# Local attention with products cut into 64x64 halves, all second-bank copies on ScalarE, and a new order on every engine

## The chip, the cores and the metric

One core of a Trainium2 chip runs the whole program. The metric is device time in microseconds (us), from the start to the end of one execution. Of the core's engines these appear below: TensorE (PE in the rows, its weight loads PEld), VectorE (DVE), ScalarE (ACT), GpSimd (POOL) and the queue of SyncE (SP), which issues the transfers.

## The reference, cut to what matters

The input is 16 images of 56x56 tokens with 32 channels. Three blocks follow each other: local attention with an MLP, global attention, and a mixture of experts. The change lies in the first, in which every 7x7 window of tokens attends to itself:

```python
h = _ln(x, norm1_g, norm1_b)                       # first normalization
h = jnp.roll(h, (SHIFT, SHIFT), (1, 2))            # cut into 7x7 windows, L = 49
qkv = h @ qkv_w.T + qkv_b                          # 4 heads of 8 channels
scores = jnp.einsum('nhqd,nhkd->nhqk', q, k) / jnp.sqrt(jnp.float32(hd)) + bias[None]
attn = jax.nn.softmax(scores, axis=-1)
o = jnp.einsum('nhqk,nhkd->nhqd', attn, v)
o = o @ out_w.T + out_b
h2 = _ln(o, norm2_g, norm2_b)                      # second normalization
y = jax.nn.gelu(h2 @ mlp_w1.T + mlp_b1, approximate=False) @ mlp_w2.T + mlp_b2
```

The sum x + y then goes through a third normalization, which begins the global attention.

## The kernel before

Four images lie side by side on the 128 partitions (4 x 32 channels). One **step** of the local attention is one row of windows of such a group: 7 image rows, 392 tokens in the free dimension, 8 windows in each image. There are 32 steps (`CHUNKS`). Within a step the 8 windows go through the softmax in four **units** of two windows, u = 0 to 3.

Each engine runs a loop over k, written out by hand, whose body is a software pipeline: in iteration k step k is in its third normalization, step k+1 in its second normalization and its MLP, step k+2 in the softmax, and step k+3 in its first normalization and its projections. Nothing but this written order and the semaphores decides what runs when; an engine that waits at a semaphore holds all that stands behind it.

For one unit: `scores` (PE, L1433) writes 4 heads of 2 windows of 4 images, `bias` (DVE, L1059) adds the relative bias, `maxima` (DVE, L1066) and `subtract` (POOL, L549) follow, `exponentials` (ACT, L702), `sums` with a reciprocal (DVE, L1074 and L1077), `probabilities` (POOL, L554), then `transposes` (PE, L1452) into two PSUM banks, which `probs_a` (ACT, L706) and `probs_b` copy out, `values` (PE, L1443), `values_copy` (DVE, L1087), `weighted_values` (PE, L1464) and a small copy `weighted_copy` (ACT, L719). `probs_b` is on ACT for units 1 and 3 (L712) and on DVE for units 0 and 2 (L1081).

For one step: a normalization is a centring product (`center_window` L1488, `out_projection` L1471 with the centring folded into its weights, `center_sum` L1494), a square on ACT (L681, L684, L686), a product with the matrix of means (`variance`, PE, L1426), a logarithm on ACT (`log_of`, L690), an exponential of half its negative (`rstd`, ACT, L694) and a product on DVE (`normalize`, L1096 to L1102). Queries and keys are `project_queries` (L1498) and `project_keys` (L1502), their copies `queries` (ACT, L726) and `keys` (DVE, L1107, four in a row). The MLP is `hidden_pair` (L1477, twice), `gelu` (ACT, L732, two pairs) and `mlp_out` (L1483, two pairs); `skip_connection` (DVE, L1115) adds the input.

The weight matrices of all products on 128 partitions are block diagonal, with one 32x32 block for each image. ScalarE's functions come from a table that has to hold the function asked for. The line `log_and_exp()` (L698) asks by name for the table that has both the logarithm and the exponential; where an activation needs a function that the table in place lacks, as GELU does, a load is put ahead of it, and carries that activation's line.

## Time and profile before

| | us |
|---|---|
| median of 3 runs | 2939.28 |
| lowest and highest | 2938.89, 2942.86 |
| the profiled execution | 2942.22 |
| its span, first to last instruction | 2940.4 |

The profiled execution is 0.1% above the median. Its span leaves out 1.8 us around the instructions. The steps of the local attention fill the time from some 90 to some 800 us; the rest, setup ahead of it and global attention and experts behind it, is not touched by the change. A busy share in the profile is an average over stages with different limits, so the rows below are taken from the steady part of the local attention, 300 to 600 or 700 us.

### The profile page before, as it was taken

How to read it: one execution, taken by the hardware profiler on the slowest of the kernel's cores; microseconds unless marked ns; L12 is line 12 of the kernel's file. 1: busy time of each engine (PE TensorE's matmuls, PEld its weight loads, DVE VectorE, ACT ScalarE, POOL GpSimd, SP SyncE). 2: the span in 40 equal slices, each digit the busy share in tenths (PEclk: the TensorE clock that was granted, in tenths of full speed). 3: DMA queues.
4: the chain of work that ended last, by engine and by line, in shares of the span. 5: the costliest groups of instructions: out<-in, count | busy, mean ns of one | idle time of the engine just before them, and what ended most of it. 6: DMA issues, size and time to landing. Idle time of an engine off the chain costs nothing.

```text
span 2940.4 us, 60075 instructions
## 1 busy us (share of the span) xinstructions
PE 2772.5 (94%) x24969; PEld 1303.0 (44%) x24969; DVE 2328.4 (79%) x3036; ACT 2038.4 (69%) x3841; POOL 614.5 (21%) x493
## 2 busy tenths in 40 slices
PE   2799999999788999999999999999999999999987
PEld 2455555555352344344343443434434344344346
DVE  6799999999568787877877878778788787787843
ACT  2477787877654777777777777777777777777762
POOL 0365656566400110101101101011010010110100
PEclk7799999999998999999999999999999999999997
DMA  3000000000183011010110100101101011010003
GB/s 95 1 24 18 19 24 19 24 18 24 36 313 76 1 23 23 1 23 1 23 23 1 23 19 5 23 1 23 23 1 23 1 23 23 1 23 1 1 1 89
DMA packets 93923, 82.13 MB, mean 28 GB/s; under 512 B 62452, under 2 KB 83541, under 8 KB 92629
## 3 DMA queue, kind: packets, MB, share of 16 engines
q1 hardware_dynamic: 92085, 78.26, 10.2%
q8 instruction: 197, 3.23, 0.5%
q14 instruction: 73, 0.60, 0.1%
q10 hardware_dynamic: 1568, 0.04, 0.0%
HBM read 39.57 MB, written 32.11 MB: 24 GB/s over the span
## 4 chain that ended last, share of the span: by engine, by line
PE 77%; DVE 15%; ACT 3%; issue 3%; DMA 2%; ACTq 1%; POOLq 0%; SPq 0%; POOL 0%; DVEq 0%
PE ps L1627 21%; PE ps L1599 20%; PE ps L1651 19%; DVE arena L1066 3%; PE ps L1661 3%; DVE arena L1107 3%; PE ps L1433 2%; DVE arena L1059 2%; DVE arena L1074 2%; PE ps L1611 2%; DVE arena L1087 2%; ACT arena L841 1%; PE ps L1706 1%; PE ps L1452 1%; DMA arena<-in_x 1%
## 5 line engine op out<-in xcount | busy, mean ns | idle before, releaser
L1221 DVE TENSOR_REDUCE arena<-ps 128x2 f32<-128x896 f32 (+1 forms) x1408 | 1455.9, 1078 | 367.0 <-PE ps L1599 366.6
L861 ACT ACTIVATE arena<-ps 128x512 f32<-128x512 f32 (+1 forms) x2464 | 1271.3, 602 | 353.6 <-PE ps L1627 339.1
L1627 PE MATMUL ps<-arena 97*128 97x512 f16 (+1 forms) x2800 | 819.1, 356 | 9.5 <-ACT arena L861 1.2
L1599 PE MATMUL ps<-arena 96*128 96x448 f16 x2800 | 772.7, 358 | 10.8 <-DVE arena L1211 8.2
L1651 PE MATMUL ps<-arena 128*32 128x512 f32 (+2 forms) x7328 | 667.1, 457 | 0.7 <-DVE arena L1243 0.7
L1627 PEld LDWEIGHTS ps<-arena 97*128 97x128 f16 (+1 forms) x2800 | 251.9, 99 | 438.3 <-ACT arena L861 170.7
L1651 PEld LDWEIGHTS ps<-arena 128*32 128x32 f32 x7328 | 236.1, 109 | 408.8 <-ACT arena L861 194.0
L609 POOL TENSOR_TENSOR tok<-arena,tok 128x128 f32<-128x128 f32 (+1 forms) x112 | 47.4, 423 | 1556.7 <-DVE arena L1243 1556.7
L1599 PEld LDWEIGHTS ps<-arena 96*128 96x128 f16 x2800 | 225.1, 99 | 298.7 <-DVE arena L1221 114.7
L554 POOL TENSOR_TENSOR arena<-arena 113x784 f32<-113x784 f32 x128 | 192.6, 1505 | 204.2 <-DVE arena L1077 204.2
L549 POOL TENSOR_TENSOR arena<-arena 113x784 f32<-113x784 f32 x128 | 192.3, 1502 | 161.2 <-DVE arena L1066 157.5
L848 ACT ACTIVATE arena<-ps 128x512 f32<-128x512 f32 x96 | 57.3, 597 | 107.9 <-PE ps L1651 107.9
L1433 PE MATMUL ps<-arena 64*49 64x196 f32 x2048 | 116.9, 344 | 14.2 <-DVE arena L1107 9.4
L1059 DVE TENSOR_TENSOR arena<-ps,relb 113x784 f32<-113x784 f32 x128 | 120.4, 940 | 11.4 <-PE ps L1433 11.4
L1066 DVE TENSOR_REDUCE arena<-arena 113x16 f32<-113x784 f32 x128 | 123.8, 967 | 3.4
L1452 PEld LDWEIGHTS ps<-cst,arena 113*128 113x128 f32 x1024 | 105.2, 142 | 47.2 <-issue 32.4
L1452 PE MATMUL ps<-cst,arena 113*128 113x113 f32 x1024 | 124.7, 265 | 1.2 <-ACT arena L712 1.2
L1074 DVE TENSOR_REDUCE arena<-arena 113x16 f32<-113x784 f32 x128 | 123.0, 961 | 0.6
L841 ACT ACTIVATE arena<-ps 1x512 f16<-1x512 f32 (+1 forms) x112 | 60.0, 536 | 86.1 <-PE ps L1611 86.0
L702 ACT ACTIVATE arena<-arena 113x784 f32<-113x784 f32 x128 | 108.8, 850 | 10.4 <-POOL arena L549 10.4
L1661 PEld LDWEIGHTS ps<-wvo,arena 128*128 128x128 f32 (+1 forms) x800 | 103.8, 189 | 20.6 <-issue 6.4
L1107 DVE TENSOR_SCALAR arena<-ps,cst,bv 128x392 f32<-128x392 f32 x128 | 78.9, 678 | 28.3 <-PE ps L1502 28.3
(185 smaller groups left out, 2592.5 us busy)
## 6 DMA issues: line engine op xcount, KB each, us to landing
arena<-qk_scratch SPq DMA_DIRECT2D x96, 196.0 KB, 4.1
qk_scratch<-arena SPq DMA_DIRECT2D x16, 448.0 KB, 4.9
arena<-ximg SPq DMA_DIRECT2D x16, 400.0 KB, 7.4
arena<-in_x SPq DMA_DIRECT2D x4, 1568.0 KB, 8.4
xa_scratch<-arena SPq DMA_DIRECT2D x32, 196.0 KB, 1.9
res_scratch<-arena SPq DMA_DIRECT2D x32, 196.0 KB, 2.0
arena<-xa_scratch SPq DMA_DIRECT2D x4, 1568.0 KB, 9.2
arena<-res_scratch SPq DMA_DIRECT2D x4, 1568.0 KB, 12.5
```

The source lines that it names most:

```text
L549: pool.tensor_tensor(s3, s3, mx[0:113, u % 2, :].rearrange("p (m o) -> p m o", o=1) .broadcast_to([113, GB * NH, L]), ALU.subtract).then_i ...
L554: pool.tensor_tensor(pr[0:113, i, :].rearrange("p (m k) -> p m k", k=64)[:, :, 0:L], ex[0:113, i, :].rearrange("p (m k) -> p m k", k=L), m ...
L861: act.activation(pk[0:rows, x % DEPTH, QC * m:QC * m + n], ps[0:rows, w % SB, 0:n], ACT.Exp, scale=float(C) ** -0.5).then_inc(att["exp"], 1)
L1059: dve.tensor_tensor(sc[0:113, u % 2, :].rearrange("p (b j n) -> p b j n", b=2, j=2), ps[0:113, 0:2, 0:2 * NH * L].rearrange("p b (j n) -> ...
L1066: dve.tensor_reduce(mx[0:113, u % 2, :], sc[0:113, u % 2, :].rearrange("p (m k) -> p m k", k=L), AX_X, ALU.max)\
L1074: dve.tensor_reduce(mx[0:113, 2 + i, :], ex[0:113, i, :].rearrange("p (m k) -> p m k", k=L), AX_X, ALU.add)\
L1221: dve.tensor_reduce(mxp[0:rows, p, 2 * u:2 * u + k], ps[0:rows, at_:at_ + k, 0:KN], AX_X, ALU.max)\
L1452: last = pe.transpose(ps[:, PT_ + k, 128 * n:128 * n + 113], pr[0:113, i, 128 * m:128 * m + 128], ident(113))
L1599: last = pe.matmul(ps[0:rows, MB + 2 * (j % 2) + n % 2, 0:KN], q2[p][0:96, T * t:T * t + rows], k2[p][0:96, KN * m:KN * m + KN], start=Tru ...
L1627: last = pe.matmul(ps[0:rows, bank, at_ % QC:at_ % QC + chunk_cols(c)], k2[p][0:97, T * t:T * t + rows], q2[p][0:97, QC * c:QC * c + chunk ...
L1651: last = pe.matmul(ps[C * g:C * (g + 1), AVB, w * h:w * h + w], vf[p][:, t, :], pk[:, x % DEPTH, at_ + w * h:at_ + w * h + w], start=(t < ...
L1661: last = pe.matmul(ps[0:rows, AVB, (C + 1) * i:(C + 1) * (i + 1)], ua[:, T * i:T * i + rows], wvo[:, :], start=True, stop=True)
```

## The change

The order of the work is rewritten on PE, ACT, DVE and POOL. `probs_b` leaves DVE: ACT copies the second bank of all four units. `variance`, `out_projection` and `center_window` become two products each, of 64 partitions into 64 partitions. `variance` uses the quarters of the array on its diagonal, the two others the quarters off it, so that `center_window` swaps the two halves of the images and `out_projection` swaps them back. In the ACT loop the call of `log_and_exp()` in every iteration is gone; the one ahead of the loop stays.

The diff, cut to its core (a part of PE's loop and the rest of DVE's is left out):

```diff
@@ -562,12 +562,14 @@
 
             for k in range(-3, CHUNKS):
                 if on(k + 2):
-                    pool.wait_ge(conv["rsum"], 4 * k + 10)
-                    probabilities(1)
+                    pool.wait_ge(conv["max"], 4 * k + 11)
+                    subtract(2)
                 if on(k):
                     pool.wait_ge(ln[2]["norm"], k + 1)
                     residual(k)
                 if on(k + 2):
+                    pool.wait_ge(conv["rsum"], 4 * k + 10)
+                    probabilities(1)
                     pool.wait_ge(conv["max"], 4 * k + 12)
                     subtract(3)
                     pool.wait_ge(conv["rsum"], 4 * k + 11)
@@ -581,8 +583,6 @@
                     subtract(1)
                     pool.wait_ge(conv["rsum"], 4 * k + 13)
                     probabilities(0)
-                    pool.wait_ge(conv["max"], 4 * k + 15)
-                    subtract(2)
 
             def slot(b):
 
@@ -711,7 +711,7 @@
 
                 act.activation(pt[:, u % 2, 4 * 113:8 * 113].rearrange("p (n q) -> p n q", q=113),
                                ps[:, PT_ + 1, :].rearrange("p (n q) -> p n q", q=128)[:, :, 0:113], ACT.Copy)\
-                   .then_inc(conv["pcopy_c"], 1)
+                   .then_inc(conv["pcopy_b"], 1)
 
...
@@ -734,71 +734,43 @@
 
             log_and_exp()
             for k in range(-3, CHUNKS):
-                if on(k + 1):
-                    act.wait_ge(conv["av"], 4 * k + 6)
-                    weighted_copy(1)
-                if on(k):
-                    act.wait_ge(conv["hid"], 4 * k + 4)
-                    gelu(2)
-                    gelu(3)
-                log_and_exp()
-                if on(k + 1):
-                    act.wait_ge(conv["av"], 4 * k + 7)
-                    weighted_copy(2)
-                    act.wait_ge(conv["ptrans"], 8 * k + 16)
-                    probs_b(3)
-                if on(k + 2):
-                    act.wait_ge(conv["sub"], 4 * k + 9)
-                    exponentials(0)
-                if on(k + 1):
-                    probs_a(3)
-                if on(k):
-                    act.wait_ge(ln[2]["center"], k + 1)
-                    square(k, 2)
-                if on(k + 1):
-                    act.wait_ge(conv["av"], 4 * k + 8)
-                    weighted_copy(3)
-                if on(k + 2):
-                    act.wait_ge(conv["sub"], 4 * k + 10)
-                    exponentials(1)
-                if on(k):
-                    act.wait_ge(ln[2]["var"], k + 1)
-                    log_of(2)
-                if on(k + 1):
-                    act.wait_ge(ln[1]["center"], k + 2)
-                    square(k + 1, 1)
                 if on(k):
                     act.wait_ge(ln[2]["std"], k + 1)
                     rstd(2)
                 if on(k + 1):
+                    act.wait_ge(ln[1]["center"], k + 2)
+                    square(k + 1, 1)
+                if on(k + 2):
+                    act.wait_ge(conv["sub"], 4 * k + 10)
+                    exponentials(1)
+                    act.wait_ge(conv["ptrans"], 8 * k + 18)
+                    probs_b(0)
+                if on(k + 1):
                     act.wait_ge(ln[1]["var"], k + 2)
                     log_of(1)
-                if on(k + 2):
-                    act.wait_ge(conv["sub"], 4 * k + 11)
-                    exponentials(2)
                 if on(k + 3):
                     act.wait_ge(ln[0]["center"], k + 4)
                     square(k + 3, 0)
                 if on(k + 2):
-                    act.wait_ge(conv["ptrans"], 8 * k + 18)
                     probs_a(0)
+                    act.wait_ge(conv["sub"], 4 * k + 11)
+                    exponentials(2)
                 if on(k + 3):
                     act.wait_ge(ln[0]["var"], k + 4)
                     log_of(0)
                     act.wait_ge(ln[0]["std"], k + 4)
                     rstd(0)
-                if on(k + 2):
-                    act.wait_ge(conv["av"], 4 * k + 9)
-                    weighted_copy(0)
                 if on(k + 1):
                     act.wait_ge(ln[1]["std"], k + 2)
                     rstd(1)
                 if on(k + 2):
                     act.wait_ge(conv["ptrans"], 8 * k + 20)
                     probs_a(1)
+                    act.wait_ge(conv["av"], 4 * k + 9)
+                    weighted_copy(0)
+                    probs_b(1)
                     act.wait_ge(conv["sub"], 4 * k + 12)
                     exponentials(3)
-                    probs_b(1)
                 if on(k + 3):
                     act.wait_ge(conv["qk"], 2 * k + 7)
                     queries(k + 3)
...
@@ -808,7 +780,32 @@
                     gelu(1)
                 if on(k + 2):
                     act.wait_ge(conv["ptrans"], 8 * k + 22)
+                    probs_b(2)
                     probs_a(2)
+                    weighted_copy(1)
+                if on(k + 1):
+                    act.wait_ge(conv["hid"], 4 * k + 8)
+                    gelu(2)
+                    gelu(3)
+                if on(k + 2):
+                    act.wait_ge(conv["av"], 4 * k + 11)
+                    weighted_copy(2)
+                if on(k + 3):
+                    act.wait_ge(conv["sub"], 4 * k + 13)
+                    exponentials(0)
+                if on(k + 2):
+                    act.wait_ge(conv["ptrans"], 8 * k + 24)
+                    probs_b(3)
+                    probs_a(3)
+                if on(k + 1):
+                    act.wait_ge(ln[2]["center"], k + 2)
+                    square(k + 1, 2)
+                if on(k + 2):
+                    act.wait_ge(conv["av"], 4 * k + 12)
+                    weighted_copy(3)
+                if on(k + 1):
+                    act.wait_ge(ln[2]["var"], k + 2)
+                    log_of(2)
 
 
...
@@ -1076,12 +1073,6 @@
                 dve.wait_ge(conv["sum"], sums_done[0])
                 dve.reciprocal(mx[0:113, 2 + i, :], mx[0:113, 2 + i, :]).then_inc(conv["rsum"], 1)
 
-            def probs_b(u):
-
-                dve.tensor_copy(pt[:, u % 2, 4 * 113:8 * 113].rearrange("p (n q) -> p n q", q=113),
-                                ps[:, PT_ + 1, :].rearrange("p (n q) -> p n q", q=128)[:, :, 0:113])\
-                   .then_inc(conv["pcopy_b"], 1)
-
             def values_copy(u):
 
...
@@ -1173,11 +1144,27 @@
                 if on(k + 2):
                     dve.wait_ge(conv["vprod"], 4 * k + 9)
                     values_copy(0)
+                    dve.wait_ge(conv["exp"], 4 * k + 10)
+                    sums(1)
+                    dve.wait_ge(conv["score"], 4 * k + 12)
                     bias(3)
                     dve.wait_ge(conv["bias"], 4 * k + 12)
                     maxima(3)
-                    dve.wait_ge(conv["ptrans"], 8 * k + 18)
-                    probs_b(0)
+                    dve.wait_ge(conv["vprod"], 4 * k + 10)
+                    values_copy(1)
+                if on(k + 3):
+                    dve.wait_ge(ln[0]["rstd"], k + 4)
+                    normalize(k + 3, 0)
+                if on(k + 1):
+                    dve.wait_ge(ln[1]["rstd"], k + 2)
+                    normalize(k + 1, 1)
...
@@ -1423,7 +1412,10 @@
 
             def variance(k):
 
-                pe.matmul(ps[:, ZB, 0:CT], cv("mean"), sq[:, :], start=True, stop=True).then_inc(ln[k]["var"], 1)
+                for h in range(2):
+                    r = slice(64 * h, 64 * h + 64)
+                    last = pe.matmul(ps[r, ZB, 0:CT], cv("mean")[r, r], sq[r, :], start=True, stop=True)
+                last.then_inc(ln[k]["var"], 1)
 
             def scores(u):
                 for i in range(2):
@@ -1468,7 +1460,10 @@
 
             def out_projection(n):
 
-                pe.matmul(ps[:, XB, 0:CT], wp[:, 256:384], oc[:, :], start=True, stop=True).then_inc(ln[1]["center"], 1)
+                for h in range(2):
+                    r, to = slice(64 * h, 64 * h + 64), 64 * (1 - h)
+                    last = pe.matmul(ps[to:to + 64, XB, 0:CT], wp[r, 256 + 64 * h:320 + 64 * h], oc[r, :], start=True, stop=True)
+                last.then_inc(ln[1]["center"], 1)
 
             def hidden_pair(j):
 
@@ -1485,9 +1480,11 @@
 
             def center_window(n):
 
-                pe.matmul(ps[:, YB, 0:CT], cg[:, n // NC, :],
-                          image(n // NC, n % NC * WS, WS)[:, :, 0:W].rearrange("p r (w c) -> p w r c", c=WS),
-                          start=True, stop=True).then_inc(ln[0]["center"], 1)
+                rows = image(n // NC, n % NC * WS, WS)[:, :, 0:W].rearrange("p r (w c) -> p w r c", c=WS)
+                for h in range(2):
+                    r, to = slice(64 * h, 64 * h + 64), 64 * (1 - h)
+                    last = pe.matmul(ps[to:to + 64, YB, 0:CT], cg[r, n // NC, r], rows[r], start=True, stop=True)
+                last.then_inc(ln[0]["center"], 1)
 
             def center_sum(n):
 
...
@@ -1558,9 +1506,9 @@
                     pe.wait_ge(conv["oc"], 4 * k + 8)
                     out_projection(k + 1)
                 if on(k + 2):
-                    pe.wait_ge(conv["bias"], 4 * k + 11)
-                    scores(3)
                     values(k + 2, 0)
+                    pe.wait_ge(conv["prob"], 4 * k + 9)
+                    transposes(0)
                 if on(k + 1):
                     pe.wait_ge(ln[1]["square"], k + 2)
                     variance(1)
@@ -1569,21 +1517,71 @@
                         pe.wait_ge(ln[2]["norm"], k + 1)
                     center_window(k + 3)
                 if on(k + 2):
-                    pe.wait_ge(conv["prob"], 4 * k + 9)
-                    transposes(0)
-                    pe.wait_ge(conv["vcopy"], 4 * k + 9)
-                    values(k + 2, 1)
+                    pe.wait_ge(conv["bias"], 4 * k + 11)
+                    scores(3)
                 if on(k + 3):
                     pe.wait_ge(ln[0]["square"], k + 4)
                     variance(0)
                 if on(k + 2):
+                    pe.wait_ge(conv["vcopy"], 4 * k + 9)
+                    values(k + 2, 1)
                     pe.wait_ge(conv["pcopy_a"], 4 * k + 9)
+                    pe.wait_ge(conv["prob"], 4 * k + 10)
+                    transposes(1)
                     pe.wait_ge(conv["vcopy"], 4 * k + 10)
                     weighted_values(0)
-                    pe.wait_ge(conv["prob"], 4 * k + 10)
-                    transposes(1)
+                if on(k + 3):
...
```

On ACT, in the steady part, before: the rows from the load behind the second pair of GELUs to the logarithm of the second normalization.

```order
L698 ACT_TABLE_LOAD
L719 ACTIVATE arena<-ps 128x2x7x7 [waits conv_av]
L712 ACTIVATE arena<-ps 128x452 [waits conv_ptrans]
L702 ACTIVATE arena<-arena 113x784 [waits conv_sub]
L706 ACTIVATE arena<-ps 128x452
L686 ACTIVATE arena<-ps 128x392 [waits norm3_center]
L719 ACTIVATE arena<-ps 128x2x7x7 [waits conv_av]
L702 ACTIVATE arena<-arena 113x784 [waits conv_sub]
L690 ACTIVATE arena<-ps,cst 128x392 [waits norm3_var]
L684 ACTIVATE arena<-ps,bv 128x392 [waits norm2_center]
L694 ACTIVATE arena<-arena 128x392 [waits norm3_std]
L690 ACTIVATE arena<-ps,cst 128x392 [waits norm2_var]
```

After, the same place, from behind the second pair of GELUs to the reciprocal root of the third normalization. (ACT's functions up to L732 keep their lines.)

```order
L702 ACT_TABLE_LOAD
L702 ACTIVATE arena<-arena 113x784 [waits conv_sub]
L712 ACTIVATE arena<-ps 128x452 [waits conv_ptrans]
L706 ACTIVATE arena<-ps 128x452
L686 ACTIVATE arena<-ps 128x392 [waits norm3_center]
L719 ACTIVATE arena<-ps 128x2x7x7 [waits conv_av]
L690 ACT_TABLE_LOAD
L690 ACTIVATE arena<-ps,cst 128x392 [waits norm3_var]
L694 ACT_TABLE_LOAD
L694 ACTIVATE arena<-arena 128x392 [waits norm3_std]
L684 ACTIVATE arena<-ps,bv 128x392 [waits norm2_center]
L702 ACTIVATE arena<-arena 113x784 [waits conv_sub]
```

Before, one load stands ahead of all exponentials and logarithms that follow. After, each logarithm that follows an exponential, and each exponential that follows a logarithm, has a load of its own, ahead of the wait of its activation. The next rows of ACT after the change, from the logarithm of the second normalization to the reciprocal roots:

```order
L690 ACT_TABLE_LOAD
L690 ACTIVATE arena<-ps,cst 128x392 [waits norm2_var]
L681 ACTIVATE arena<-ps,gnc 128x392 [waits norm1_center]
L706 ACTIVATE arena<-ps 128x452
L702 ACT_TABLE_LOAD
L702 ACTIVATE arena<-arena 113x784 [waits conv_sub]
L690 ACT_TABLE_LOAD
L690 ACTIVATE arena<-ps,cst 128x392 [waits norm1_var]
L694 ACT_TABLE_LOAD
L694 ACTIVATE arena<-arena 128x392 [waits norm1_std]
L694 ACTIVATE arena<-arena 128x392 [waits norm2_std]
L706 ACTIVATE arena<-ps 128x452 [waits conv_ptrans]
```

In a whole iteration ACT now has 8 loads, where it had 2: ahead of `rstd(2)`, `log_of(1)`, `exponentials(2)`, `log_of(0)`, `rstd(0)`, the first GELU, `exponentials(0)` and `log_of(2)`. In the whole program there are 250 loads after and 70 before; 29 iterations have all 8.

On PE, before, the weighted values of unit 3, the variance of the third normalization (L1426), the output projection (L1471), and further on the variance of the second normalization with the centring of the next step (L1488):

```order
L1464 MATMUL ps<-arena 32x49 [waits conv_vcopy,conv_pcopy_a]
L1464 MATMUL ps<-arena 32x49 x15
L1426 MATMUL ps<-arena,cst 128x392 [waits norm3_square]
L1471 MATMUL ps<-arena,wp 128x392 [waits conv_oc]
L1433 MATMUL ps<-arena 49x196 [waits conv_bias]
L1433 MATMUL ps<-arena 49x196 x7
L1443 MATMUL ps<-wp,arena 49x128 x4
L1426 MATMUL ps<-arena,cst 128x392 [waits norm2_square]
L1488 MATMUL ps<-ximg,arena 128x392 [waits norm3_norm]
```

After, the same place; `variance` is L1417, `out_projection` L1465, `center_window` L1486, `values` L1435, `transposes` L1444:

```order
L1456 MATMUL ps<-arena 32x49 [waits conv_vcopy,conv_pcopy_a]
L1456 MATMUL ps<-arena 32x49 x15
L1417 MATMUL ps<-arena,cst 64x392 [waits norm3_square]
L1417 MATMUL ps<-arena,cst 64x392
L1465 MATMUL ps<-arena,wp 64x392 [waits conv_oc]
L1465 MATMUL ps<-arena,wp 64x392
L1435 MATMUL ps<-wp,arena 49x128 x4
L1444 MATMUL ps<-cst,arena 128x113 [waits conv_prob]
L1444 MATMUL ps<-cst,arena 128x113 x7
L1417 MATMUL ps<-arena,cst 64x392 [waits norm2_square]
L1417 MATMUL ps<-arena,cst 64x392
L1486 MATMUL ps<-ximg,arena 64x392 [waits norm3_norm]
```

The halves of a variance and those of the product with which it shares the array stand next to each other, twice in an iteration; the scores of unit 3 have moved from ahead of the second pair to behind it, the transposes of unit 0 from behind it to ahead of it.

## Rows read from the trace of the kernel before

**Rows 1.** Windows: stretch, its length, busy us (and instructions) of each engine.

```profile
300.00:500.00 200.00, 192.65 (x2674) 113.07 (x2672) 185.93 (x283) 159.13 (x292) 122.19 (x86) 1.00 0.06 22
```

**Rows 2.** One line, L732, 300 to 600 us: ns min/median/max, first and last start.

```profile
L732 ACT ACT_TABLE_LOAD  x14: 1283/1283/1283, 308.2 to 585.3; - x14
```

**Rows 3.** Groups of instructions, whole span: count, busy us, mean ns, idle before.

```profile
L698 ACT ACT_TABLE_LOAD x35 | 44.9, 1283 | 0.6
...
L732 ACT ACT_TABLE_LOAD x32 | 41.1, 1283 | 0.6
```

**Rows 4.** Timeline around the GELUs of one step: start us, us, engine, line.

```profile
437.41 1.06 ACT L732 ACTIVATE arena<-ps,bv 128x392 f32<-128x392 f32 x2
...
438.37 0.55 ACT L706 ACTIVATE arena<-ps 128x452 f32<-128x452 f32 x1
...
439.66 1.07 ACT L732 ACTIVATE arena<-ps,bv 128x392 f32<-128x392 f32 x2 [0.60 <-PE ps L1477]
...
440.74 1.28 ACT L698 ACT_TABLE_LOAD   x1
...
442.04 0.26 ACT L719 ACTIVATE arena<-ps 128x98 f32<-128x98 f32 x1
```

**Rows 5.** Groups by line and shape, 300 to 600 us.

```profile
L702 ACT ACTIVATE arena<-arena 113x784 f32<-113x784 f32 x57 | 48.4, 850 | 0.0
...
L706 ACT ACTIVATE arena<-ps 128x452 f32<-128x452 f32 x56 | 30.5, 545 | 2.4 <-PE ps L1452 2.4
...
L690 ACT ACTIVATE arena<-ps,cst 128x392 f32<-128x392 f32 x43 | 25.2, 586 | 27.8 <-PE ps L1426 27.8
...
L1081 DVE COPY arena<-ps 128x452 f32<-128x452 f32 x28 | 17.3, 617 | 0.0
```

**Rows 6.** Timeline of DVE and PE in the same step.

```profile
432.65 0.53 DVE L1096 SCALAR_TENSOR_TENSOR arena<-ps,gnc,arena 128x392 f32<-128x392 f32 x1
...
433.70 0.93 PE L1498 MATMUL ps<-arena,wp 128*128 128x392 f32 x2
...
434.46 0.82 PE L1502 MATMUL ps<-arena,wp 128*128 128x392 f32 x2
...
435.32 2.46 DVE L1107 TENSOR_SCALAR arena<-ps,cst,bv 128x392 f32<-128x392 f32 x4 [0.81 <-PE ps L1502]
...
437.10 0.56 PE L1464 MATMUL ps<-arena 113*32 113x49 f32 x32
...
437.85 0.88 PE L1433 MATMUL ps<-arena 64*49 64x196 f32 x16 [0.19 <-DVE arena L1107]
...
438.66 0.93 PE L1477 MATMUL ps<-arena,w1f 64*128 64x392 f32 x4
...
441.46 0.85 PE L1483 MATMUL ps<-arena,w2t 128*32 128x392 f32 x4
...
442.24 0.99 PE L1452 MATMUL ps<-cst,arena 113*128 113x113 f32 x8
...
443.17 0.65 PE L1443 MATMUL ps<-wp,arena 128*49 128x128 f32 x8
...
443.74 0.93 PE L1494 MATMUL ps<-arena,cst 128*128 128x392 f32 x2
```

**Rows 7.** Timeline of PE in the first steps.

```profile
106.38 1.10 PE L1443 MATMUL ps<-wp,arena 128*49 128x128 f32 x8
107.40 1.67 PE L1488 MATMUL ps<-ximg,arena 128*128 128x392 f32 x2
...
117.68 0.88 PE L1433 MATMUL ps<-arena 64*49 64x196 f32 x16 [1.30 <-DVE arena L1107]
...
120.21 1.56 PE L1433 MATMUL ps<-arena 64*49 64x196 f32 x16 [1.16 <-DVE arena L1059]
```

**Rows 8.** Windows of PE behind it: busy us, then the granted clock.

```profile
126.00:126.50 0.50, 0.50 (x30) 0.50 0.00 0
126.50:127.00 0.50, 0.21 (x16) 1.00 0.00 0
```

More of the change, by code:

```diff
@@ L1117, in skip_connection @@
                    .then_inc(conv["t1"], 1)
[L1119 removed]
+            for k in range(-3, CHUNKS):
                 if on(k + 1):
[L1121 to L1139 removed]
+                    dve.wait_ge(conv["exp"], 4 * k + 8)
                     sums(3)
@@ L1417, in _ @@
             for g in range(G):
[L1418 removed]
+                for h in range(2):
+                    r, to = slice(64 * h, 64 * h + 64), 64 * (1 - h)
+                    pe.matmul(ps[to:to + 64, 6, g:g + 1], cg[r, g, r], gn[r, g, 0:1], start=True, stop=True)
             pe.matmul(ps[:, 4, 3:4], wp[:, 256:384], bv[:, BV:BV + 1], start=True, stop=False)
@@ new lines, in _ @@
+                if on(k + 2):
+                    pe.wait_ge(conv["prob"], 4 * k + 11)
+                    transposes(2)
+                if on(k + 3):
+                    pe.wait_ge(conv["kz"], k + 4)
+                    pe.wait_ge(conv["qz"], k + 4)
+                    scores(0)
+                if on(k + 1):
+                    pe.wait_ge(conv["gelu"], 4 * k + 6)
+                    hidden_pair(2)
+                if on(k + 2):
+                    pe.wait_ge(conv["oc"], 4 * k + 10)
+                    weighted_values(2)
@@ new lines, in _ @@
+                if on(k + 3):
+                    pe.wait_ge(conv["bias"], 4 * k + 13)
+                    scores(1)
+                if on(k + 1):
+                    mlp_out((0, 1))
+                    pe.wait_ge(conv["gelu"], 4 * k + 8)
+                    mlp_out((2, 3))
+                if on(k + 2):
+                    pe.wait_ge(conv["prob"], 4 * k + 12)
+                    transposes(3)
+                    pe.wait_ge(conv["oc"], 4 * k + 11)
+                    values(k + 2, 3)
@@ L1587, in _ @@
+                if on(k + 1):
+                    pe.wait_ge(conv["t1"], k + 2)
+                    center_sum(k + 1)
+                if on(k + 3):
+                    pe.wait_ge(conv["bias"], 4 * k + 14)
+                    scores(2)
+                if on(k + 2):
+                    pe.wait_ge(conv["pcopy_a"], 4 * k + 12)
+                    pe.wait_ge(conv["vcopy"], 4 * k + 12)
+                    weighted_values(3)
             pe.wait_ge(ln[2]["norm"], CHUNKS)
```

97 lines of the change are left out of this document (24 added, 73 removed).

## The prediction

> **What bounds the kernel now.** First the windows: in 200 us of the steady local attention PE is busy for 192.65 us, DVE for 185.93, ACT for 159.13 and POOL for 122.19, at the full granted clock [rows 1]. The first GELU load of each step starts at 308.2 us for the first and at 585.3 for the fourteenth [rows 2], so a step takes 277.1 / 13 = 21.3 us. Per step PE is then busy for 20.5 us, DVE for 19.8, ACT for 16.96; ACT stands idle for 4.36. PE and DVE share the bound, and ACT has a fifth of the step to spare. Then the loads of ACT's table: 35 + 32 in the local attention, each 1283 ns [rows 3], two in a step.
>
> **The change part by part.** *Halves on PE.* Now a product of 392 columns on the whole array holds PE for 0.76 us (434.46 less 433.70), while eight products of 196 columns on quarters, 1568 columns in all, take 0.81 (438.66 less 437.85) [rows 6]: four quarters work at once. So two whole products become one such time, twice in a step, 1.5 us less at best; nothing less if the halves queued up. The variance that has no partner gains nothing.
>
> *The second bank.* DVE loses two copies of 617 ns, 1.2 us a step, and ACT gains two of 545 ns [rows 5]. In a run of ACT instructions the next starts 0.10 us before the last has ended (438.37 against 437.41 + 1.06) [rows 4], so they cost it 0.9 us.
>
> With these two alone PE would stand near 19.0, DVE near 18.6, ACT near 17.9 us a step, and a step would come down by about 1.2 us. But there is a third part.
>
> *The loads.* The call that asked for the joint table is gone from the loop, and the order of ACT shows six more loads in a step. The trace prices one: GELU ends at 440.73, the load starts at 440.74 and takes 1.28, and the next activation starts at 442.04 [rows 4]. With the 0.10 us of overlap that its neighbours lose, that is 1.40 us. Six make 8.4 us, and ACT needs 16.96 + 0.9 + 8.4 = 26.3 us a step. A load stands ahead of its activation's wait, so it can run while ACT waits now; that is in the sum, since 26.3 has no waits at all. ACT becomes the bound, and 26.3 is the least that a step can take.
>
> The Trainium skill, page "ScalarE: Activation LUTs", section "What ACT_TABLE_LOAD costs", gives 1283 ns for the load and about 1380 ns more for a drain ahead of it, 2.66 us for a switch. The trace agrees with the first number and shows nothing of the second. By the page, a step's eight loads would cost 11 us more than here, and the sum would be some 320 us higher.
>
> *What waits remain.* Follow ACT from the end of the last small copy (`weighted_copy(3)`) to the end of `rstd(0)`. Six loads stand there, 6 x 1.30 = 7.8 us. Between them are eleven activations: two exponentials of 850 ns, two copies of 545, and seven logarithms, roots and squares taken at 586 [rows 5], 6.9 us, less 0.10 for each of the five that no load follows: 6.4. Together 14.2 us, in which the other engines catch up: the products that ACT needs there are short, and each has a load or an exponential to hide behind.
>
> From there the path leaves ACT. `normalize(0)` starts 0.15 us later (a hop taken large; the hops seen below are 0.04 to 0.07) and takes 0.53. Then come on PE the queries, 0.76, the values of unit 2, 0.57, and the keys' product, 0.82; DVE's `keys` starts 0.04 after it and takes 2.46; 0.07 later come the scores of the next step [rows 6]. In the old order other PE work stands beside this. The new one puts PE's work behind it without a gap: from the scores of unit 0 to the weighted values of unit 3 three times scores at 0.81, one hidden pair at 0.85 (its 0.93 less an overlap as between the projections), two weighted values at 0.5, two pairs of MLP products at 0.78, transposes 0.92, values 0.57, centring 0.85 [rows 6]: 8.2 us. After a hop of 0.07 the small copy, 0.26 [rows 4], closes the circle. Each of these waits holds the engine's whole queue: behind a late hidden pair stand PE's transposes and scores, and DVE's biases wait for these. With 0.07 after the normalization that is 0.68 + 0.07 + 2.15 + 0.04 + 2.46 + 0.07 + 8.2 + 0.07 + 0.26 = 14.0 us. ACT's own work beside it (two loads, GELUs, copies, two exponentials, queries) is about 11 us, so ACT waits for some 2 to 3 of these 14, at the second hidden pair, at `exponentials(0)` and at the last small copy. A step: 14.2 + 14.0 = 28.2 us.
>
> *The clock.* PE will have pauses that it has not now. The longest is between the weighted values of unit 0 and the queries: ACT passes from `square(0)` to `rstd(0)` in 0.5 + 1.3 + 0.85 + 1.3 + 0.6 + 1.3 + 0.6 = 6.5 us and DVE adds 0.7, while PE has only a variance, values, transposes and weighted values to do, 2.8. That leaves about 4 us. In the first steps of the profile, pauses of 1.30 and 1.16 us round 1.4 us of work were followed by half clock: scores took 1.56 us for 0.88 [rows 6, 7], and the granted clock went back from 0.50 to 1.00 only at 126.5, 6.3 us after work resumed at 120.21 [rows 7, 8]. At half clock a whole product is busy for 1.67 us where it takes 0.93 at full, 0.74 more, and values 1.10 for 0.65, 0.45 more [rows 6, 7]. Queries, values and the keys' product come just behind the pause: 0.74 + 0.45 + 0.74 = 1.9 us more on the path. If half clock outlasts the keys' copies, as the 6.3 us would have it, the hidden pair and transposes in their shadow come out of it and add up to 1 us: 1.9 to 2.9 us, nothing where the clock holds. I take it that it falls in four steps of five, 0.8 x 2.4 = 1.9 us in the mean, and a step of 30.1.
>
> **The sum.** 29 iterations carry all eight loads. Each costs 30.1 - 21.3 = 8.8 us: 255 us. The other six extra loads (180 less 29 x 6) lie in the filling and draining, mostly on the path: 6 x 1.3 = 8 us. Setup and the later stages stay. The profiled execution took 2942.22 us, 0.1% over the median of 2939.28; from it, 2942 + 255 + 8 = 3205, and from the median 3202. I say **3200 us**, 8.9% slower.
>
> **The rivals.**
> *The clock holds.* For it: long stretches behind the fill show full clock [rows 1], though PE hardly pauses there. A step is 28.2 us: 29 x 6.9 + 8 = 208, **3150 us**.
> *ACT is the only bound*, its waits vanish since the loads fill them, and the path of 14.0 us is shorter than I count it (DVE and PE overlap better): 26.3 us a step, 29 x 5.0 + 8 = 153, **3095 us**. Against it, `keys` and PE's 8.2 us behind it are in series by the written order.
> *Not slower.* The loads hide in ACT's waits altogether. ACT idles for 4.36 us a step, so what is added, 0.9 and six loads, would have to be within that: a load may cost 0.58 us at most; 67 rows say 1.28 [rows 3]. If they cost nothing, PE and DVE decide with their 1.2 us: 2942 - 31 x 1.2 = **2905 us**.
> *A switch costs more than its row*, because a load between exponential and logarithm drains more than one beside a GELU. With as much again as the load itself, 1.3 us, on each of six: 29 x 7.8 = 226 more, **3425 us**. All 67 rows speak against it, but none of them lies between an exponential and a logarithm. The page cited above states such a drain.
> *PE stays at half clock* for most of a step: more than 3250 us.
>
> **How the numbers follow.** Loads paid and the clock falling in most steps, 3165 to 3250: 0.57. The clock holds, 3115 to 3165: 0.25. ACT alone, 3070 to 3115: 0.07. Above 3250, by the clock or the drain: 0.08. Loads hidden: 0.03. A range of 3105 to 3250 leaves out under 0.2. The runs of before differ by 0.13%, and 0.2% is about what a measurement here can tell from no change: faster 0.02, same 0.01, slower 0.97.
>
> **What the profile after would show.** ACT_TABLE_LOAD at the lines of the logarithm, the root and the exponential, 1283 ns each, 250 in all. In the steady windows ACT busy for near 87% (26.3 of 30.1), DVE near 62%, PE between 65 and 80% with a granted clock below 1, and ACT named as the releaser of PE's and DVE's waits. The two halves of a variance and the two of its partner together in about 0.8 us. If the loads are there and ACT is still idle for more than 4 us a step, the path of 14.0 is too short; if the granted clock is 1.00, the clock's term was wrong; if there are two loads in a step, everything is.

## The result, and the profile after

| | before | after |
|---|---|---|
| median of 4 runs each, us | 2941.07 (2938.89 to 2943.0) | 3190.94 (3188.99 to 3191.3) |
| ratio, 95% interval | | 1.0848 (1.083 to 1.0867) |
| profiled execution, its span, us | [rows 1 to 8] are of this one | 3188.99, 3187.2 |
| one step of the local attention, us | 21.3 | 29.58 |

The change costs 249.9 us, 8.5%. The windows of the steady local attention (stretch, length, then busy us and instructions of PE, PE's weight loads, DVE, ACT and POOL, then the granted clock, the DMA share and GB/s):

```profile
300.00:500.00 200.00, 154.82 (x2048) 85.53 (x2050) 131.73 (x192) 173.13 (x265) 87.49 (x61) 0.86 0.04 14
```

Against [rows 1], PE fell from 192.65 busy us to 154.82, DVE from 185.93 to 131.73, and ACT rose from 159.13 to 173.13: 86.6% of the time. No engine is full, and ACT is nearest. The granted clock is 0.86. The groups of table loads over the whole span (line, count, busy us, mean ns, idle before) answer to [rows 3]:

```profile
L690 ACT ACT_TABLE_LOAD x92 | 118.0, 1283 | 1.7
L694 ACT ACT_TABLE_LOAD x62 | 79.5, 1283 | 1.1
L702 ACT ACT_TABLE_LOAD x60 | 77.0, 1283 | 1.1
L732 ACT ACT_TABLE_LOAD x32 | 41.1, 1283 | 0.6
```

With four single ones there are 250. They stand at the logarithm (L690), the root (L694), the exponential (L702) and GELU (L732). The joint load of [rows 3] is gone from the loop. Who waits for whom between 300 and 600 us, some ten steps (waiting engine and line, the one waited for: us in total, times, longest):

```profile
DVE arena L1087 <- ACT arena L694: 36.8, 10, 4.1
...
PE ps L1495 <- DVE arena L1087: 34.9, 10, 4.2
...
ACT arena L732 <- PE ps L1472: 23.5, 20, 2.3
...
PE ps L1417 <- ACT arena L684: 18.4, 10, 1.8
...
ACT arena L719 <- PE ps L1456: 8.3, 10, 0.8
```

Before the queries PE waits for the normalization in every step, 3.5 us in the mean and 4.15 in the step below, and that for ACT's root. Its wait ahead of a variance (L1417), 1.8 us, is for one of ACT's squares, and so is another like it. The chain that ended last, from one step to the next (start us, us, engine and line; without "arena" or "ps" it is a load):

```profile
439.59 0.26 ACT arena L719
...
439.87 1.28 ACT L690
...
441.77 1.28 ACT L694
...
445.27 1.28 ACT L690
...
448.08 1.28 ACT L702
...
450.25 1.28 ACT L690
...
452.15 1.28 ACT L694
...
453.45 0.54 ACT arena L694
...
454.01 0.64 DVE arena L1087
...
454.69 1.67 PE ps L1495 x2
456.36 1.03 PE ps L1435 x8
457.39 1.61 PE ps L1499 x2
459.00 0.81 PE ps L1456 x32
```

From the small copy (ends 439.85) to the root (ends 453.99) the path runs through ACT alone, with all six extra loads on it. Then come the normalization and three products at near double their time. This is one step; the mean of ten is 29.58 us.

### The profile page after: what moved, and what is told of

It is laid out like the page before. It is cut to its first block, busy times and chain, and to the rows that moved or that the text cites. A ratio compares the mean times of both kernels' runs of the same rounds, so it can differ in the third digit from the quotient of the medians.

```text
span 3187.2 us, 60879 instructions
## 1 busy us (share of the span) xinstructions
PE 2828.7 (89%) x25297; PEld 1313.9 (41%) x25297; DVE 2308.1 (72%) x2972; ACT 2302.2 (72%) x4085; POOL 617.2 (19%) x493
## 4 chain that ended last, share of the span: by engine, by line
PE 76%; ACT 16%; DVE 3%; DMA 2%; issue 1%; ACTq 1%; POOL 0%; POOLq 0%; SPq 0%; DVEq 0%
PE ps L1625 19%; PE ps L1597 18%; PE ps L1649 17%; ACT L690 4%; PE ps L1659 3%; ACT L694 2%; PE ps L1425 2%; PE ps L1609 2%; ACT arena L690 2%; PE ps L1495 2%; PE ps L1472 2%; PE ps L1435 2%; PE ps L1444 2%; PE ps L1456 2%; ACT arena L702 2%
## 5 line engine op out<-in xcount | busy, mean ns | idle before, releaser
L1417 PE MATMUL ps<-arena,cst 64*64 64x392 f32 x384 | 95.9, 581 | 104.1 <-ACT arena L684 58.7
L1495 PE MATMUL ps<-arena,wp 128*128 128x392 f32 x64 | 51.9, 913 | 107.1 <-DVE arena L1087 107.1
L1078 DVE TENSOR_TENSOR arena<-ps,cst 113x512 f32<-113x512 f32 x128 | 87.7, 686 | 69.2 <-PE ps L1435 69.1
L1425 PE MATMUL ps<-arena 64*49 64x196 f32 x2048 | 128.5, 354 | 9.4 <-DVE arena L1098 6.4
L1444 PE MATMUL ps<-cst,arena 113*128 113x113 f32 x1024 | 133.4, 276 | 1.6 <-POOL arena L554 1.6
L1444 PEld LDWEIGHTS ps<-cst,arena 113*128 113x128 f32 x1024 | 105.9, 147 | 56.1 <-issue 52.1
L702 ACT ACTIVATE arena<-arena 113x784 f32<-113x784 f32 x128 | 109.7, 857 | 19.7 <-POOL arena L549 19.3
```

What stands on the lines that cost most here:

```text
L702: act.activation(ex[0:113, u % 2, :], sc[0:113, u % 2, :], ACT.Exp).then_inc(conv["exp"], 1)
L1425: last = pe.matmul(ps[64 * hf:64 * hf + L, k, NH * L * i:NH * L * (i + 1)], qz[64 * k:64 * k + 64, i, w], kz[64 * k:64 * k + 64, :, w], st ...
L1444: last = pe.transpose(ps[:, PT_ + k, 128 * n:128 * n + 113], pr[0:113, i, 128 * m:128 * m + 128], ident(113))
```

## Experiments

Each kernel was timed against the kernel before on the same chip in the same batch; the ratios are to that. Theory A is the prediction's own account: the six extra loads of a step lengthen the path through ACT, and the clock falls behind PE's pause. The rivals are that the order, the halves or the copies lose the time, or that a switch costs more than its row.

**e1: the new kernel with the dropped call put back**, behind the GELUs that its first exponential follows:

```diff
                     gelu(2)
                     gelu(3)
+                log_and_exp()
                 if on(k + 2):
```

> The changed kernel with one call put back: the joint table of logarithm and exponential is asked for behind the second pair of GELUs, so that a step has 2 loads again in place of 8; halves, copies and the new order stay. Theory A, the loads are the whole loss (on ScalarE, and through the pauses that they give TensorE): the rest of the change then shows its own worth, TensorE near 18.4 to 19 us a step and VectorE 18.6, a step of 18.6 to 20.1 in place of 21.3, 2857 to 2905 us. Theory B, the new order is itself worse, since it puts the MLP and the transposes in series behind the keys: a step above 21.3 us, over 2945 us.

2901.82 us, ratio 0.9866 (0.9851 to 0.9881): not 8.5% slower but 1.3% faster than before. A step takes 20.04 us. Its windows and its chain:

```profile
300.00:500.00 200.00, 192.62 (x2968) 108.56 (x2960) 189.40 (x280) 178.04 (x330) 129.87 (x91) 1.00 0.06 22
```
```profile
406.41 0.60 ACT arena L690
...
410.28 0.88 PE ps L1418 x4
...
413.26 0.86 PE ps L1496 x2
...
414.69 0.87 PE ps L1500 x2
...
415.58 2.48 DVE arena L1099 x4
```

The chain goes round the same stations as in the new kernel, without loads, and the queries and the keys' product take 0.86 and 0.87 at full clock. So with the call back the whole loss is gone.

**e2: the kernel before without its call.** The loads alone, in the old order, with whole products and the copies on DVE.

```diff
                     gelu(3)
-                log_and_exp()
                 if on(k + 1):
```

> The kernel before with only the call of the joint table taken out of the loop: 250 loads in place of 70, 8 in a step, in the old order and with whole products. Theory A: ScalarE needs 16.96 + 8.4 = 25.4 us a step without any wait; with some waits left 26 to 29, so 3080 to 3170 us, and a granted clock under 1 where TensorE pauses. Theory B, the loss is the new order's: the old order hides most of the loads in ScalarE's 4.36 us of waits, a step under 23.5, under 3005 us.

3171.43 us, ratio 1.0787 (1.077 to 1.0803), a step of 28.84, the granted clock of the window at 0.92. The loads without anything else of the change make nearly its whole loss; the time is 1 us past the end of the forecast. The rest of the change, which gains 1.3% in e1, does not pay while the loads are there: the step is 0.74 us longer with it (29.58), and the granted clock lower (0.86). How much of that is the clock was not separated.

**e8: a joint load ahead of `log_of(1)` in the new kernel**, so that five loads stand in a step, not eight or two.

```diff
                 if on(k + 1):
+                    log_and_exp()
                     act.wait_ge(ln[1]["var"], k + 2)
                     log_of(1)
```

> The changed kernel with the joint table asked for ahead of the logarithm of the second normalization, in place of the load that stands there: the loads ahead of the exponentials of unit 2, of the logarithm and of the root of the first normalization are then not needed, five loads a step in place of eight. ScalarE's stretch loses 3 x 1.30 = 3.9 us of a step of 29.6. If the pause ahead of the queries, shorter by 2.6 us, no longer lets the clock fall, 1.7 to 2.2 us more: a step of 23.5 to 24.0, 3015 to 3035 us. If the clock falls as before: 25.7, 3070 to 3085 us. If the loads cost in proportion to their number, 3046 us.

3020.44 us, ratio 1.026 (1.0244 to 1.0275), a mean step of 23.87: as forecast in time. The clock still falls, but earlier in the step, and is back ahead of the queries, whose pair takes 0.93. Not every step pays for it. Of the 22 steps from 278 to 804 us six take 25.0 to 25.2 us, the other 16 23.45. Starts of the queries in two steps, then a window behind the first (length, busy us and instructions of the engines, granted clock, DMA share, GB/s):

```profile
445.43 0.93 PE L1496 MATMUL ps<-arena,wp 128*128 128x392 f32 x2
468.89 0.93 PE L1496 MATMUL ps<-arena,wp 128*128 128x392 f32 x2
```
```profile
446.00:485.00 39.00, 33.87 (x520) 19.01 (x518) 31.43 (x47) 35.28 (x59) 22.09 (x15) 1.00 0.04 12
```

**e11: one load on the path of e1**, between the last logarithm and the last root.

```diff
                     log_of(0)
+                    log_and_exp()
                     act.wait_ge(ln[0]["std"], k + 4)
                     rstd(0)
```

> The same with the one load more between the logarithm and the reciprocal root of the first normalization, on the path to the queries, where ScalarE does not wait. 1.3 to 1.4 us a step: 2940 to 2946 us; under 2915 us if the path is elsewhere.

2943.12 us, ratio 1.0004 (0.9995 to 1.0013), a step of 21.29: 1.25 more than e1 for a load of 1.28, as forecast. With the steps of e8 that the clock leaves alone this begins a series: over e1's 20.04, one load more costs 1.25 us a step and three cost 3.41 (23.45 - 20.04). Six cost 9.54 in the new kernel, but 2.0 of this are the clock's, as e9 shows below; without it they cost 7.54. Each load costs 1.14 to 1.26 us, no more than its row, so nothing is left for a drain.

**e10: one load in a wait of ACT in e1**, behind `square(2)`, where e1's ACT waits 0.83 us for weighted values and then 0.53 for a variance.

```diff
                     square(k + 1, 2)
+                    log_and_exp()
                 if on(k + 2):
```

> The changed kernel with the joint table put back (2902 us), and one load of the same table more in a step, behind the square of the third normalization, where ScalarE waits 0.83 us for the weighted values of unit 3 and 0.53 for the variance. If a load costs only what the waits do not cover, nothing or up to 0.1 us a step: 2900 to 2906 us. If a load costs its 1.28 to 1.40 us wherever it stands: 2940 to 2946 us.

2917.13 us, ratio 0.9919 (0.9906 to 0.9933), a step of 20.50, 0.46 more than e1: neither forecast. Its chain goes from one such load (430.74 to 432.03) through the small copy (432.04) to the output projection (432.35). The timeline one step later, behind another (451.25 to 452.53):

```profile
451.92 0.88 PE L1419 MATMUL ps<-arena,cst 64*64 64x392 f32 x4
...
452.85 0.88 PE L1467 MATMUL ps<-arena,wp 64*64 64x392 f32 x4
...
452.85 0.59 ACT L690 ACTIVATE arena<-ps,cst 128x392 f32<-128x392 f32 x1
```

The small copy queued behind the load comes late, and the output projection that needs it starts 0.93 us behind the variance. In e1 it starts 0.44 behind (405.93 against 405.49), so the two pairs no longer share the array. The load was hidden for ACT's logarithm and not for PE.

**e3 and e9: fillers against the clock.** In the new kernel, products that nothing reads fill PE's pause ahead of the queries, so that the clock might stay up: 15 of 120 columns in e3, 11 in e9.

```diff
+            def filler(n):
+                for _ in range(n):
+                    pe.matmul(ps[:, 0, CT:512], cv("mean"), cv("ident")[:, 0:512 - CT], start=True, stop=True)
...
+                if on(k) and on(k + 3):
+                    pe.wait_ge(conv["bias"], 4 * k + 12)
+                    filler(15)
                 if on(k + 3):
                     pe.wait_ge(ln[0]["norm"], k + 4)
                     project_queries(k + 3)
```

> The changed kernel with 15 products of 120 columns, whose results nobody reads, behind the weighted values of unit 0, in TensorE's pause of 4.15 us ahead of the queries. Theory A (the pause lets the clock fall, and half clock lies on the path through queries, values, keys and the hidden pair): the granted clock of the steady part goes from 0.86 to near 1.00, queries take 0.93 for 1.67, and a step falls by 1.9 to 2.7 us of its 29.6, 3115 to 3140 us. Rival (ScalarE's own work sets the step, so the clock costs nothing): the clock rises, the time stays within 3180 to 3195 us.

3139.61 us, ratio 1.0673 (1.0656 to 1.0689), a mean step of 27.88, at the end of theory A's forecast. The pair of queries takes 0.83 to 0.93 instead of 1.67. But the steps are of two kinds. Of the 24 from 188 to 857 us 16 take 27.5 to 27.6 us; there the 15 fillers take 3.61 us and end ahead of the normalization. In the other eight, 28.3 to 28.6 us, the fillers are done only behind it. One of these is the step from 438 to 466 us, with a fall of the clock ahead of the fillers: they take 4.29 and end 0.8 us late. A window of PE there (its last figures are the granted clock, the DMA share and GB/s):

```profile
461.00:462.00 1.00, 1.00 (x34) 0.50 0.00 0
```

> As the filled pause, with 11 products in place of 15: the 15 took 4.29 us and ended 0.8 us after the normalization that the queries wait for. If the clock holds as with 15, the step loses another 0.6 to 0.8 us of its 27.9, 3115 to 3123 us, and the whole price of the clock in the changed kernel is 2.3 to 2.5 us a step. If the shorter filling lets the clock fall again in some steps: 3135 to 3190 us.

3130.24 us, ratio 1.0646 (1.063 to 1.0662), a mean step of 27.58, between the two forecasts. The forecast took the 4.29 us and the 0.8 for those of every step; they are those of a step with a fall. Four fillers fewer gave back what such steps lost in e3, 0.3 us in the mean. The clock still falls in some steps of e9, but from 568 to 731 us it does not, and a step there is no shorter than the mean. A window over that stretch, then the chain from one pair of queries to the next, with all eight loads in the step:

```profile
568.00:731.00 163.00, 130.43 (x1894) 80.23 (x1884) 113.58 (x167) 151.01 (x232) 77.35 (x54) 1.00 0.05 17
```
```profile
655.13 0.93 PE ps L1500 x2
...
656.63 0.87 PE ps L1504 x2
...
657.53 2.48 DVE arena L1098 x4
...
682.03 0.64 DVE arena L1087
...
682.71 0.93 PE ps L1500 x2
```

The fillers are not on this chain. So a step with all the loads takes 27.58 us at full clock (655.13 to 682.71), and the clock costs the new kernel 29.58 - 27.58 = 2.0 us a step.

**e4 to e7: the rest of the change without the loads.** Halves alone (e4), all second-bank copies on ACT alone (e5) and both (e6) in the old order; and e1 with whole products (e7). The halves of e4 and e6 are those of the change; one of the three places:

```diff
-                pe.matmul(ps[:, ZB, 0:CT], cv("mean"), sq[:, :], start=True, stop=True).then_inc(ln[k]["var"], 1)
+                for h in range(2):
+                    r = slice(64 * h, 64 * h + 64)
+                    last = pe.matmul(ps[r, ZB, 0:CT], cv("mean")[r, r], sq[r, :], start=True, stop=True)
+                last.then_inc(ln[k]["var"], 1)
```

In e5 and e6 ACT gets the copies of units 0 and 2 that DVE had; unit 0's:

```diff
                     act.wait_ge(conv["ptrans"], 8 * k + 18)
+                    probs_b02(0)
                     probs_a(0)
...
-                    dve.wait_ge(conv["ptrans"], 8 * k + 18)
-                    probs_b(0)
```

In e7 whole products take the halves' place in e1; one of the three:

```diff
-                for h in range(2):
-                    r, to = slice(64 * h, 64 * h + 64), 64 * (1 - h)
-                    last = pe.matmul(ps[to:to + 64, XB, 0:CT], wp[r, 256 + 64 * h:320 + 64 * h], oc[r, :], start=True, stop=True)
-                last.then_inc(ln[1]["center"], 1)
+                pe.matmul(ps[:, XB, 0:CT], wp[:, 256:384], oc[:, :], start=True, stop=True).then_inc(ln[1]["center"], 1)
```

> The kernel before with the halves alone: variance, output projection and centring of the windows as two products of 64x64 each; copies, order and loads as before. Two pairs in a step share the array, 1.5 us less of TensorE's 20.5. Theory A: part of it is paid out, since VectorE stands at 19.8 of 21.3 and is on the path too, 0.3 to 1.2 us a step, 2904 to 2932 us. Rival, VectorE is the bound and takes it all: 2936 to 2945 us.

> The kernel before with the second-bank copies alone: ScalarE copies the second bank of units 0 and 2 too, just ahead of the first, VectorE's two copies are gone; whole products, old order, two loads a step. VectorE falls to 18.6 us a step, ScalarE rises to 17.9, TensorE stays at 20.5. Theory A, each engine by itself bounds part of the step: 0.3 to 0.8 us a step are paid out, 2917 to 2932 us. Rival, the old order ties the engines together so that one part alone gives nothing, as the halves alone gave nothing: 2936 to 2945 us.

> The kernel before with the halves and the second-bank copies, still in the old order, two loads a step: TensorE 19.0, VectorE 18.6, ScalarE 17.9 us a step. If the two parts together make the gain that the changed kernel shows with its loads put right, 2900 to 2912 us. If the new order is needed for it, 2920 to 2945 us.

> The changed kernel with the joint table put back and whole products in place of the halves: new order, all second-bank copies on ScalarE. TensorE needs 1.5 us a step more than the 19.3 that it is busy for with halves. If TensorE then bounds the step, 20.8 us, some 0.8 over the 20.0 with halves: 2918 to 2932 us. If the halves do nothing here either: 2899 to 2905 us.

| | old order | new order |
|---|---|---|
| neither | before, 1 | not run |
| halves | e4 2941.14, 0.9998 (0.9989 to 1.0007) | not run |
| copies | e5 2930.23, 0.9949 (0.9935 to 0.9962) | e7 2929.43, 0.9953 (0.994 to 0.9967) |
| both | e6 2928.34, 0.9946 (0.9932 to 0.996) | e1 2901.82, 0.9866 (0.9851 to 0.9881) |

In the old order the halves bring nothing: the rival held there. The shares of e4's chain between 400 and 443 us say why:

```profile
by line: DVE arena L1066 13.1%; DVE arena L1107 11.5%; DVE arena L1074 11.0%; DVE arena L1087 8.4%; DVE arena L1059 8.2%; PE ps L1438 8.1%; issue 6.4%; PE ps L1469 4.5%; PE ps L1457 4.3%; PE ps L1485 4.0%; PE ps L1508 4.0%; PE ps L1491 3.2%
```

Five lines of DVE hold half of it, and none of the products that were halved is among the rest. In e5, with two copies gone from DVE, its share of the whole chain is 5%, in e4 15%. Yet with the copies moved too, the old order gains nothing more from the halves, and the new order nothing without them: a step of 20.84 in e7, 20.04 in e1. So in the new order the halves are worth 0.8 us a step. The written order puts the partners next to each other in both, and in e6 variance and output projection do share the array (416.05 to 416.89). But the centring of the windows (L1504) starts 0.94 us behind its variance there, when that is done, since it waits for DVE's third normalization (L1110, to 419.43):

```profile
418.54 0.88 PE L1435 MATMUL ps<-arena,cst 64*64 64x392 f32 x4
419.48 0.91 PE L1504 MATMUL ps<-ximg,arena 64*64 64x392 f32 x4
```

In e1 this pair takes 0.71 us (408.24 to 408.95), in e7, as whole products, 1.46 (420.42 to 421.88): most of the 0.8. That the order does this and nothing else was not tested by itself.

**e12: a try for more.** In e1 the variance of the third normalization and its logarithm are moved ahead of the last weighted values and the last small copy, where ACT waits.

```diff
                     square(k + 1, 2)
+                if on(k + 1):
+                    act.wait_ge(ln[2]["var"], k + 2)
+                    log_of(2)
                 if on(k + 2):
                     act.wait_ge(conv["av"], 4 * k + 12)
                     weighted_copy(3)
-                if on(k + 1):
-                    act.wait_ge(ln[2]["var"], k + 2)
-                    log_of(2)
...
-                if on(k):
-                    pe.wait_ge(ln[2]["square"], k + 1)
-                    variance(2)
                 if on(k + 1):
                     pe.wait_ge(conv["oc"], 4 * k + 8)
...
+                if on(k + 1):
+                    pe.wait_ge(ln[2]["square"], k + 2)
+                    variance(2)
                 if on(k + 2):
                     pe.wait_ge(conv["pcopy_a"], 4 * k + 12)
```

> The changed kernel with the joint table put back, and the variance of the third normalization moved ahead of the weighted values of unit 3 on TensorE, and its logarithm ahead of the last small copy on ScalarE, since the path of that kernel runs through both (weighted values 0.49, variance 0.83, logarithm). The logarithm comes 0.4 to 0.5 us earlier, the output projection loses its partner, 0.4 us of TensorE's time. If the path decides, 2887 to 2894 us; if TensorE's own time does (19.3 of 20.0 us), 2900 to 2914 us.

2921.8 us, ratio 0.9932 (0.9918 to 0.9945), a step of 20.68, worse than e1 and outside both forecasts. Its chain now goes through the copy (435.25) and an output projection that has lost its partner and takes 0.88 us (435.49).

e1 stays the best version: 1.3% under the kernel before.

## Why the prediction was right, step by step

**The whole.** 3200 was said, 3190.94 came. A step grew by 29.58 - 21.31 = 8.27 us; 29 of them make 240, which leaves about 10 for the filling and draining. The prediction had 255 and 8.

**The loads** are what it said: 250 in all, 1283 ns each. The rival of a drain fell. Between the last logarithm and root of the first normalization in a step there is nothing but the load (timeline, start us and us):

```profile
441.16 0.59 ACT L690 ACTIVATE arena<-ps,cst 128x392 f32<-128x392 f32 x1
...
441.77 1.28 ACT L694 ACT_TABLE_LOAD   x1
443.06 0.53 ACT L694 ACTIVATE arena<-arena 128x392 f32<-128x392 f32 x1
```

The logarithm ends at 441.75, the load runs from 441.77 to 443.05, the root starts at 443.06; and e11 paid 1.25 us for one more. The Trainium skill, page "ScalarE: Activation LUTs", section "What ACT_TABLE_LOAD costs", has about 1380 ns of drain on top of its 1283. These rows show the 1283 and not the drain.

**ACT's stretch** was put at 14.2 us and measures 14.1 (439.85 to 453.99).

**The path outside ACT** was put at 14.0 us, and at 15.9 with the clock. In e9's steps at full clock it measures 27.58 - 14.14 = 13.4, in the new kernel 15.4. The 14.0 was 0.6 too long, mainly by one term. PE's work behind `keys` takes 7.5 (432.03 to 439.53; 8.2 said): two pairs of MLP products were priced at 0.78 each, but all four take 0.80 together.

```profile
435.00 0.87 PE L1478 MATMUL ps<-arena,w2t 128*32 128x392 f32 x8
...
435.80 1.00 PE L1444 MATMUL ps<-cst,arena 113*128 113x113 f32 x8
```

The rest fits: the normalization and its hops take 0.70 (0.75 said), the three products 2.40 up to the keys' start (2.19 said), `keys` 2.48.

**The clock.** The mechanism was right, the share of steps and the price were not. All 44 products of the queries between 277 and 899 us, those of 22 steps, took 857 to 1022 ns, where those of e9 take 492 to 597 at full clock: half clock in every step, not in four of five. The first row below is that line's (ns min/median/max, first and last start), the second a window of PE (length, busy us, granted clock):

```profile
L1495 PE MATMUL ps<-arena,wp x44: 857/924/1022, 277.3 to 899.2; 128*128 128x392 f32 x44
```
```profile
454.00:455.00 1.00, 0.31 (x1) 0.53 0.00 0
```

The steps take 29.17, 29.53 and 30.04 us in turn, so the clock costs 1.6, 2.0 and 2.5. In two of three PE pauses for 4.15 us and works at half clock, 1.2 GHz, just behind it, here to 461. The queries, values and keys' product then take 4.31 us (454.69 to 459.00), where e9 takes 2.37 at full clock (655.13 to 657.50). In one of these two, the one shown, half clock outlasts the keys' copies as well, and the next scores start 0.5 us later for it. In the third the clock falls earlier, behind a pause of 1.84 us, the pause ahead of the queries is 2.48, and half clock comes a second time for the queries:

```profile
474.16 0.59 PE L1417 MATMUL ps<-arena,cst 64*64 64x392 f32 x2 [1.84 <-ACT arena L684]
...
484.73 1.66 PE L1495 MATMUL ps<-arena,wp 128*128 128x392 f32 x2 [2.48 <-DVE arena L1087]
```
```profile
475.00:481.00 6.00, 5.25 (x38) 2.73 (x31) 3.69 (x5) 5.92 (x8) 3.33 (x3) 0.50 0.19 68
```

The mean is 2.0 us, where 0.8 x 2.4 = 1.9 was said. That these agree is luck: the share was too small and the price of a fall too high. What is left between the 30.1 and the 29.58 is the path that was 0.6 too long. A clock that holds would have given 27.58 us a step, not the rival's 28.2.

**ACT's waits** were put at 2 to 3 us of the 14.0, and with the clock at 30.1 - 26.3 = 3.8 us a step; ACT is idle for 13.4% of 29.58, 4.0 us. The prediction named more than 4 as the sign of a path taken too short. The figure stands just at that edge, but the path was taken too long; the clock makes up for it. 2.35 of them are the GELUs' waits for the two hidden pairs (L732 for L1472, 23.5 in ten steps) and 0.83 the last small copy's; the exponentials hardly wait.

**Halves and copies** were to bring 1.2 us a step, and 2905 us if the loads cost nothing; e1, without the six, shows 1.27 and 2901.82. That the halves would save up to 1.5 of PE's time by themselves was too simple. One pair does as said, four half products in 0.71 us (444.12 to 444.83, where the scores start):

```profile
444.12 0.55 PE L1417 MATMUL ps<-arena,cst 64*64 64x392 f32 x2 [1.84 <-ACT arena L684]
...
444.83 1.00 PE L1425 MATMUL ps<-arena 64*49 64x196 f32 x16
```

The other does not: its variance starts at 439.45, the projection must await the small copy and starts at 439.90, and the next product stands at 440.71. It takes 1.26 us, against 1.51 for the two whole products in e7 (417.50 to 419.01).

## What to carry to other kernels

When an edit drops a call that asks for something explicitly (here a table that serves two functions), count what is then inserted in its place, in every iteration, before pricing anything else. A wait on an engine covers a new instruction only if nothing queued behind it there is wanted by another engine: the load in ACT's wait cost 0.46 us of its 1.28 through a copy that PE needed. And a saving that measures as nothing alone may need the order round it: the halves were worth 0 in the old order and 0.8 us a step in the new. Last, a mean step can hold steps of different kinds: e3's 27.88 is made of 27.6 and of 28.3 to 28.6, and only the starts of one line, step by step, tell them apart.

## What the runs showed of the hardware that was not expected

Four MLP products on 32 columns each share the array as well as two do, 0.80 us against 0.78. The clock's fall is not tied to the longest pause. In the step from 425 to 455 us the new kernel passes pauses of 1.84 and 1.85 us (ahead of 444.12 and 447.68) at full clock and is at half behind the one of 4.15; in one step of three it is at half behind the 1.84, as above (474.16). With the last pause filled, e9's clock falls in some steps behind a pause of 1.86, and in the steps from 568 to 731 us, with pauses as long (1.85 ahead of 675.70), not at all. The pause of a step with a fall:

```profile
454.94 0.88 PE L1417 MATMUL ps<-arena,cst 64*64 64x392 f32 x4 [1.86 <-ACT arena L681]
```

Filling one pause made the falls fewer and moved them; why they come where they do was not settled.
